# Three-layer product network: layer 2 of chunk 0 summed in two parts, loads and ScalarE reordered, the result added on VectorE

**Profiler page.** How to read it: one execution, slowest core, us unless ns; L and a number is a source line. 1 busy time by engine, 2 the same in 40 slices (tenths; PEclk the granted TensorE clock), 3 DMA queues, 4 the chain that set the end, 5 groups by cost and what they waited for, 6 DMA issues and landing times.

```text
span 492.4 us, 6750 instructions
## 1 busy us (share of the span) xinstructions
PE 482.7 (98%) x2476; PEld 312.8 (64%) x2476; DVE 442.3 (90%) x329; ACT 314.1 (64%) x402; POOL 347.8 (71%) x152
## 2 busy tenths in 40 slices
PE   8997979999999999999999999999999999999998
PEld 3443446676776667677666667766666776766764
DVE  2595999999998999999999999999999999997874
ACT  1326378595866759586675958667595866758340
POOL 1040387987879698787969878796987879698600
PEclk9999999999999999999999999999999999999999
DMA  7999664555636455653546465353556535051000
GB/s 214 254 241 252 171 203 143 183 186 175 182 101 212 120 169 166 182 180 102 204 120 178 156 184 182 105 199 121 172 162 183 187 103 176 1 162 53 0 1 0
DMA packets 23552, 74.95 MB, mean 152 GB/s; under 512 B 4191, under 2 KB 5456, under 8 KB 21472
## 3 DMA queue, kind: packets, MB, share of 16 engines
q1 hardware_dynamic: 22688, 74.13, 50.0%
q10 hardware_dynamic: 832, 0.40, 0.4%
HBM read 74.51 MB, written 0.00 MB: 151 GB/s over the span
## 4 chain that ended last, share of the span: by engine, by line
PE 91%; DVE 3%; ACT 2%; issue 2%; DMA 1%; SPq 1%; DVEq 0%; ACTq 0%
PE acc L677 27%; PE acc L618 18%; PE acc L652 13%; PE acc L653 13%; PE acc L657 13%; PE acc L643 4%; DVE z L322 2%; PE acc L709 1%; PE prev L704 1%; ACT prev L487 1%; DMA fields<-xf 1%; DVE z L313 1%; ACT z_hi L469 0%; ACT prev L480 0%; ACT prev L481 0%
## 5 line engine op out<-in xcount | busy, mean ns | idle before, releaser
L445 POOL TENSOR_TENSOR z_lo<-z,z_hi 128x1024 fp32r<-128x1024 f32 x144 | 340.9, 2392 | 94.1 <-ACT z_hi L469 93.7
L322 DVE TENSOR_TENSOR z<-prev,fields 128x1024 f32<-128x1024 f32 (+2 forms) x224 | 366.5, 1676 | 32.2 <-ACT prev L481 19.5
L469 ACT CAST z_hi<-z 128x1024 fp32r<-128x1024 f32 x144 | 151.0, 1049 | 73.5 <-PE acc L657 41.2
L677 PE MATMUL acc<-z,w_sb 128*64 128x256 f32 x1280 | 141.4, 380 | 0.0
L677 PEld LDWEIGHTS acc<-z,w_sb 128*64 128x64 f32 x1280 | 90.6, 137 | 49.3 <-issue 5.3
L652 PE MATMUL acc<-z_hi,w_hi 128*128 128x512 f32 x288 | 120.7, 419 | 0.4 <-ACT prev L487 0.4
L653 PE MATMUL acc<-z_hi,w_lo 128*128 128x512 f32 x288 | 112.4, 390 | 0.0
L618 PE MATMUL acc<-z,w_sb 120*128 120x512 f32 x224 | 99.1, 592 | 0.0
L657 PE MATMUL acc<-z_lo,w_hi 128*128 128x512 f32 x288 | 89.3, 391 | 2.6 <-POOL z_lo L445 2.6
L487 ACT ACTIVATE prev<-acc,bias_sb 32x512 f32<-32x512 f32 x128 | 82.5, 644 | 2.5
L618 PEld LDWEIGHTS acc<-z,w_sb 120*128 120x128 f32 x224 | 42.4, 190 | 48.1 <-issue 46.5
(11 more groups left out here) (38 smaller groups left out, 66.3 us busy)
## 6 DMA issues: line engine op xcount, KB each, us to landing
shifted<-xs SPq DMA_DIRECT2D x45, 384.0 KB
fields<-xf SPq DMA_DIRECT2D x32, 512.0 KB, 5.2
fields<-xf SPq DMA_DIRECT2D x16, 1024.0 KB, 5.2
fields<-xf SPq DMA_DIRECT2D x32, 256.0 KB, 6.3
shifted<-xs SPq DMA_DIRECT2D x45, 96.0 KB
own<-xs SPq DMA_DIRECT2D x16, 192.0 KB
shifted<-xs SPq DMA_DIRECT2D x15, 192.0 KB
own<-xs SPq DMA_DIRECT2D x16, 48.0 KB
```

The costliest lines, as they stand in the source:

```text
L322: return nc.vector.tensor_tensor(z.rearrange("p (t n) -> p t n", n=CHUNK), prev[:, None, :].to_broadcast([128, b - a, CHUNK]), slot[:, at ...
L445: nc.gpsimd.tensor_tensor(z1_lo[:, slot, :], z1[:, slot, :], z1_hi[:, slot, :].bitcast(fp32), ALU.subtract).then_inc(z1_lo_made, 1)
L469: nc.scalar.copy(z1_hi[:, n % RING1, :], z1[:, n % RING1, :]).then_inc(z1_hi_made, 1)
L677: last = nc.tensor.matmul(acc[H * h:H * (h + 1), :], w2_sb[:, j * H:(j + 1) * H], z2[:, at:at + HALF], start=g == 0 and t == a, stop=g == ...
```

**Timings so far.**

| what | value |
|---|---|
| median of 3 runs | 494.23 us |
| profiled execution: time / span of its trace | 494.22 us / 492.4 us |
| PE (TensorE matmul) busy | 482.7 us, 98% |
| DVE (VectorE) busy | 442.3 us, 90% |
| POOL (GpSimd) busy | 347.8 us, 71% |
| ACT (ScalarE) busy | 314.1 us, 64% |
| DMA moved | 74.95 MB, mean 152 GB/s |
| PE's share of the chain that ended last | 91% |

**Reference program.**

```
prev = x
for w, b in ((w0, b0), (w1, b1), (w2, b2)):        # 128 outputs each
    h = prev.shape[1]                               # 40, 64, 64
    out = einsum('bhd,bmd,ohm->bod', prev, x, w.reshape(128, h, 40)) + b[None, :, None]
    out = relu(out)
    prev = out[:, :64]                              # goes on to the next layer
    direct.append(out[:, 64:])                      # goes to the result
feat = concatenate(direct, axis=1).sum(-1)          # 512 x 192
return feat @ wl.T                                  # 512 x 1
```

**Modification.**

- Opening: 2 warm-up matmuls in place of 4; splits 8 and 9 of chunk 0 and split 2 of chunk 1 are taken in three passes.
- Layer 2 of chunk 0: pieces 0 and 1 (12 tiles) are summed behind layer 0 of chunk 1, ahead of layer 1 of chunk 1; pieces 2 and 3 (8 tiles) behind layer 1 of chunk 1, where turn 1 began with all 20. VectorE's order follows.
- Loads: the weights of layer 2 come in two parts with a semaphore each, the first ahead of the fields of chunk 1; the fields of chunk 2 go ahead of the shifted rows of chunk 3.
- ScalarE: the high part of `w1` ahead of `own_to_psum(1)`; in the opening and turn 1 `direct` behind `side_b`.
- End: the first 480 results are scaled and added on VectorE, one matmul with a column of ones sums the partitions, ScalarE copies them out. The last 32 stay as they were.

```
-WHOLE = {0: tuple(range(SPLITS)), 1: (0, 1, 2, 3), CHUNKS - 1: (5, 8)}
+WHOLE = {0: tuple(range(SPLITS - 2)), 1: (0, 1, 3), CHUNKS - 1: (5, 8)}
-WARM_UPS, WARM_UPS_LATER = 4, 3
+WARM_UPS, WARM_UPS_LATER = 2, 3
...
 # sync (loads)
             for k in range(PAIRS):
                 load_shifted(1, k)
+            for r in range(2):
+                load_weights(sp, w2_sb, w2, H, w2_here[0], 0, r)
             load_fields(1, 0)
...
-            for h in range(2):
-                for r in range(2):
-                    load_weights(sp, w2_sb, w2, H, w2_here, h, r)
-            for c in range(CHUNKS):
+            for r in range(2):
+                load_weights(sp, w2_sb, w2, H, w2_here[1], 1, r)
+            load_own(3)
+            load_fields(2, 0)
+            for k in range(PAIRS):
+                load_shifted(3, k)
+            load_fields(2, 1)
+            for c in range(1, CHUNKS):
...
 # vector
             product2(0, 0)
-            product1(1, 0)
-            product1(1, 1)
-            for c in range(CHUNKS + 1):
+            product2(0, 1)
+            for s in range(5):
+                product1(1, s)
+            sum01(0)
+            product0(2, 0)
+            product0(2, 1)
+            product1(1, 5)
+            product0(2, 2)
+            product0(2, 3)
+            for s in range(6, SPLITS):
+                product1(1, s)
+            product2(0, 2)
+            product2(0, 3)
+            product1(2, 0)
+            product1(2, 1)
+            for c in range(1, CHUNKS):
                 turn(c)
-            dve.wait_ge(y_done, 1)
-            nc.vector.tensor_copy(y_sb[:, 0:B - CB], y_most).then_inc(y_copied, 1)
...
+            nc.vector.tensor_scalar(y_parts[:, :], feat01[:, 0:most], wl_sb[:, 0:1], None,
+                                    ALU.mult).then_inc(y_parts_made, 1)
...
+            nc.vector.scalar_tensor_tensor(y_parts[:, :], feat01[:, CB:B], wl_sb[:, 1:2], y_parts[:, :],
+                                           ALU.mult, ALU.add).then_inc(y_parts_made, 1)
...
+            for h in range(2):
+                rows = slice(H * h, H * (h + 1))
+                of = y_parts[rows, :].rearrange("p (q h b) -> p q h b", h=2, b=CB // 2)[:, :, h, :]
+                nc.vector.scalar_tensor_tensor(
+                    of, feat2[rows, 0:LAST * CB // 2].rearrange("p (q b) -> p q b", b=CB // 2),
+                    wl_sb[rows, 2 + 3 * h:3 + 3 * h], of, ALU.mult, ALU.add).then_inc(y_parts_made, 1)
+            sum2(LAST)
...
 # scalar
-            own_to_psum(1)
             nc.scalar.copy(w1_hi[:, :], w1_raw[:, :]).then_inc(w1_hi_made, 1)
-            evacuate1(0)
-            evacuate0(1)
+            own_to_psum(1)
+            high_part(8)
+            high_part(9)
+            side_a1(0)
+            for quadrant in range(4):
+                side_b1(0, quadrant)
+            direct1(0)
             own_to_psum(2)
+            side_a0(1)
+            for quadrant in range(4):
+                side_b0(1, quadrant)
+            direct0(1)
...
+            act.wait_ge(y_most_done, 1)
+            nc.scalar.copy(y_sb[:, 0:B - CB], y_most).then_inc(y_most_copied, 1)
...
 # tensor
-            for c in range(CHUNKS + 1):
-                if c == 1:
-                    pe.wait_ge(w2_here, 16 * sum(weight_loads(h, r) for h in range(2) for r in range(2)))
+            for g in range(2):
+                sums2(0, g)
+            turn(0)
+            for g in range(2, PIECES):
+                sums2(0, g)
+            for c in range(1, CHUNKS + 1):
                 turn(c)
...
+            pe.wait_ge(y_parts_made, 4)
+            nc.tensor.matmul(y_most, ones[:, :], y_parts[:, :], start=True, stop=True).then_inc(y_most_done, 1)
```

More of the change, by code:

```diff
@@ L107, in cin_kernel @@
         y_sb = direct01[0:1, 0:B]
+        ones = sb("ones", [128, 1])
+        y_parts = sb("y_parts", [128, B - CB])
         w0b_raw = z2[0:P0, 0:T0 * O]
@@ L126, in cin_kernel @@
         w1_here = [[sem(f"w1_here{h}_{r}") for r in range(2)] for h in range(2)]
-        w2_here = sem("w2_here")
+        w2_here = [sem(f"w2_here{h}") for h in range(2)]
         small_here = sem("small_here")
@@ L153, in cin_kernel @@
         feat2_done = sem("feat2_done")
-        y_done = sem("y_done")
-        y_copied = sem("y_copied")
+        ones_made = sem("ones_made")
+        y_parts_made = sem("y_parts_made")
+        y_most_done = sem("y_most_done")
+        y_last_done = sem("y_last_done")
+        y_most_copied = sem("y_most_copied")
+        y_last_copied = sem("y_last_copied")
         y_stored = sem("y_stored")
@@ L288, in _ @@
                     load_fields(c + 2, 1)
-            sp.wait_ge(y_copied, 1)
+            sp.wait_ge(y_most_copied, 1)
             sp.dma_start(out[:, 0:B - CB], y_sb[:, 0:B - CB]).then_inc(y_stored, 16)
-            sp.wait_ge(y_copied, 2)
+            sp.wait_ge(y_last_copied, 1)
             sp.dma_start(out[:, B - CB:B], y_sb[:, B - CB:B]).then_inc(y_stored, 16)
@@ L382, in p2 @@
                 def p2(g):
-                    if c < CHUNKS and (c, g) != (0, 0):
+                    if c < CHUNKS:
                         product2(c, g)
                 p1(2)
-                if c > 0:
-                    p0(0)
-                    p0(1)
+                p0(0)
+                p0(1)
                 p1(3)
                 p1(4)
-                if c == 0:
-                    p0(0)
-                    p0(1)
                 p2(0)
@@ L405, in turn @@
                 p1(9)
-                if c >= 1:
-                    sum2(c - 1)
+                sum2(c - 1)
                 p2(2)
@@ L413, in _ @@
             nc.vector.memset(direct01[:, :], 0.0).then_inc(zeros_made, 1)
+            nc.vector.memset(ones[:, :], 1.0).then_inc(ones_made, 1)
             for i, (a, b) in enumerate(HALVES0):
@@ L427, in _ @@
             product2(0, 0)
-            product1(1, 0)
-            product1(1, 1)
-            for c in range(CHUNKS + 1):
-                turn(c)
-            dve.wait_ge(y_done, 1)
-            nc.vector.tensor_copy(y_sb[:, 0:B - CB], y_most).then_inc(y_copied, 1)
-            dve.wait_ge(y_done, 2)
-            nc.vector.tensor_copy(y_sb[:, B - CB:B], y_last).then_inc(y_copied, 1)
+            product2(0, 1)
[14 more added lines that the diff above has]
+            for c in range(1, CHUNKS):
+                turn(c)
+            dve.wait_ge(small_here, 64)
+            most = B - CB
+            dve.wait_ge(feat01_done, CHUNKS + 1)
+            nc.vector.tensor_scalar(y_parts[:, :], feat01[:, 0:most], wl_sb[:, 0:1], None,
+                                    ALU.mult).then_inc(y_parts_made, 1)
+            dve.wait_ge(y_parts_made, 1)
+            nc.vector.scalar_tensor_tensor(y_parts[:, :], feat01[:, CB:B], wl_sb[:, 1:2], y_parts[:, :],
+                                           ALU.mult, ALU.add).then_inc(y_parts_made, 1)
+            dve.wait_ge(y_parts_made, 2)
+            dve.wait_ge(feat2_done, LAST)
+            for h in range(2):
[5 more added lines that the diff above has]
+            sum2(LAST)
+            dve.wait_ge(y_last_done, 1)
+            nc.vector.tensor_copy(y_sb[:, B - CB:B], y_last).then_inc(y_last_copied, 1)
         @block.gpsimd
@@ L533, in side_b1 @@
                 side_b(1, acc1, prev1, prev1_made, quadrant)
[L535 to L539, removed]
             def evacuate2(q):
@@ L557, in turn @@
                     side_a1(c)
+                if c == 1:
+                    for quadrant in range(4):
+                        side_b1(c, quadrant)
+                    direct1(c)
                 hi(c + 1, 2)
-                if inner:
+                if 1 < c < CHUNKS:
                     direct1(c)
@@ L589, in _ @@
             act.dma_start(wl_sb[:, 0:3], wl).then_inc(small_here, 16)
+            act.dma_start(wl_sb[H:O, 3:6], wl[0:H, :]).then_inc(small_here, 16)
+            act.dma_start(wl_sb[0:H, 3:6], wl[H:O, :]).then_inc(small_here, 16)
             own_to_psum(0)
             load_weights(act, w1_raw, w1, O, w1_here[0][0], 0, 0)
-            act.dma_start(wl_sb[H:O, 3:6], wl[0:H, :]).then_inc(small_here, 16)
-            act.dma_start(wl_sb[0:H, 3:6], wl[H:O, :]).then_inc(small_here, 16)
             act.wait_ge(small_here, 64)
@@ L598, in _ @@
                     act.wait_ge(w1_here[h][r], 16 * weight_loads(h, r))
+            nc.scalar.copy(w1_hi[:, :], w1_raw[:, :]).then_inc(w1_hi_made, 1)
             own_to_psum(1)
-            nc.scalar.copy(w1_hi[:, :], w1_raw[:, :]).then_inc(w1_hi_made, 1)
-            evacuate1(0)
-            evacuate0(1)
+            high_part(8)
[4 more added lines that the diff above has]
+            direct1(0)
             own_to_psum(2)
+            side_a0(1)
+            for quadrant in range(4):
+                side_b0(1, quadrant)
+            direct0(1)
             for c in range(CHUNKS + 1):
                 turn(c)
+            act.wait_ge(y_most_done, 1)
```

(23 more changed lines are left out.)

**After the run.** The kernel now needs 1.2% less time.

The changed kernel takes 488.35 us (median of 4, 487.9 to 489.11) against 494.43 us (494.07 to 495.68): a ratio of 0.9875, 95% interval 0.9858 to 0.9891, about 6.1 us. The profiled executions differ by 5.1 us, 494.22 to 489.11 and span 492.4 to 487.3; the profiled one was the longest of the four.

A forecast was written before the change was run, and what follows sets the result against it. It took VectorE to bound the opening and TensorE to run gapless from about 90 us, with VectorE full too; 494.2 - 4.4 (opening) - 1.3 (tail) = 488.5 us, range 484.5 to 491.5.

The forecast's parts named there:

- the opening: Start of the kernel, where TensorE waits: VectorE's gain of 2.65 us plus 1.8 us from fewer warm-ups, 4.4 us.
- VectorE sets the opening: Before layer 1 of chunk 1: products come in order behind VectorE, so its filled idle gap counts, 2.65 us.
- a danger: Chunk 1: twelve weight loads ahead of its fields land late, VectorE stalls, about 497 us; slower by over 0.2%: 0.05.
- The warm-ups: Kernel start: half the warm-ups let the expansion start about 2.2 us earlier, counted 1.8 us for slower first instructions.
- TensorE's filled gap: Before layer 1 of chunk 1: 12 tiles (5.3 us) fill TensorE's 2.75 us gap; lead beyond VectorE's is waited away in chunk 2.
- The end: Tail: one matmul in place of four, most of the second half and part of the 480-column copy leave the path, about 1.3 us.

The follow-up runs named there:

- the two runs ahead of these: TensorE's and VectorE's order put back in the changed kernel, 495.54 us; the new end alone on the kernel before, 492.86 us.

**Why the prediction was right, and which terms were off.**

The forecast was 488.5 us, a gain of 5.7: 4.4 in the opening, where VectorE stands idle, and 1.3 at the end. Measured were 488.35 us, 6.1 by the medians; the two traces differ by 5.1, of which 3.4 lie in the opening and 1.7 at the end.

**The main cause.** Two parts carry most of it. VectorE's new order together with the new order of the loads, put alone into the kernel before, took 491.95 us against 494.58, ratio 0.9941 (0.9926 to 0.9956); in its trace the last layer 2 sums begin at 467.67 us in place of 470.01, so 2.34 of the 3.39 us that the opening gives. The new end alone took 492.86 us against 495.07, ratio 0.9954 (0.9939 to 0.9969), 1.7 us in its trace. The two ratios make 1.05% of the 1.25% of the whole change. The rest, about 1.0 us by the ratios (within what the intervals leave open) and 3.39 - 2.34 = 1.05 us by the traces, is left for TensorE's order, the warm-ups, ScalarE's order, the earlier loads of `wl` and the three splits that go from fp32 to three passes. It is not split further: no run tells the first three apart by its interval, and the last two were not run. The forecast put those three splits at nothing. By the traces such a split takes TensorE 6 instructions at 0.23 us in place of 4 at 0.43, so all three save it about 1.0 us of work (an estimate), against waits of 0.29 and 0.67 us that two of them bring.

**VectorE sets the opening: right, and incomplete.** The forecast took the gain from VectorE's idle gap of 2.65 us ahead of layer 1 of chunk 1, which a layer 2 product of chunk 0 now fills. The gap is filled; the products of layer 1 behind it come earlier, and with them the low parts that TensorE waits for (four waits with 2.6 us before, one of 0.7 us in the run with VectorE's order and the loads). But VectorE's order alone on the kernel before gave nothing: 495.9 us, ratio 1.0021. VectorE then waited 3.14 us for the fields of chunk 2, which the old order issues from 61.3 us on, behind the shifted rows of chunk 3; ScalarE was held up with it, and TensorE waited 2.42 us for ScalarE, with a low granted clock for 4 us behind that. With the fields issued from 52.7 us on these waits are gone. The order of the loads alone was not run. The forecast read the loads only as a danger, the layer 2 weights ahead of the fields of chunk 1; that danger did not show, and it missed that the new order of the loads is what lets VectorE keep its lead, by the traces through its other move, that of the fields of chunk 2.

**The warm-ups: right in size at their place, wrong as a term of the sum.** The forecast counted 1.8 us for the shorter warm-up: 2.2 for the earlier start, less 0.4 for a slower pace of the first instructions. TensorE does start layer 1 of chunk 0 2.39 us earlier (22.35 to 19.96), and the slower pace did not show: the first eight instructions of the expansion took 3.60 us in both kernels (3.76 with half the warm-ups alone on the kernel before). But on the kernel before, half the warm-ups alone changed nothing that the interval shows (495.48 against 495.21 us, ratio 0.998 to 1.0028), because ScalarE waited until 19.56 us for two small loads that the change issues earlier. And in the changed kernel, putting the warm-ups back cost 0.56 us in the trace at the last layer 2 sums and 1.59 by the medians (489.94 us, ratio 0.9888 beside the 0.9875 of the change, whose intervals overlap). Most of the earlier start is lost by layer 0 of chunk 1, where 0.97 of 2.45 us are left: in the changed kernel ScalarE waits for `w1` until 24.71 us, and the two splits of chunk 0 that now need its low part make TensorE wait 0.29 and 0.67 us.

**TensorE's filled gap: right that it is worth little.** The forecast said that what TensorE is ahead beyond VectorE it waits for in chunk 2, once. By equal work TensorE is 73.75 - 70.92 + 5.33 (the 12 tiles) = 8.16 us ahead at the end of layer 1 of chunk 1, and 3.81 us ahead at layer 0 of chunk 3 (89.94 to 86.13). It waits 2.74 us because only 8 tiles of layer 2 are left to cover ScalarE's evacuation of layer 1, which takes from 72.57 to 77.23 us, and 0.60 and 0.66 us for low parts that begin behind that block; with one high part of ScalarE put ahead of the block these last two waits were gone and the first was 3.72 us. So it is ScalarE's block and not VectorE's order that takes the lead away at this place. With TensorE's order put back alone in the changed kernel, layer 0 of chunk 3 starts at 85.83 us, no later than with the change, and the kernel takes 489.8 us, ratio 0.9892.

**The end: right, a little small.** 1.3 us were counted; the traces show 1.7, and the new end alone on the kernel before 2.3 by the ratio (1.5 to 3.0). The forecast left part of the 480-column copy on the path. With the copy on ScalarE, after one matmul of 0.97 us in place of four, it runs beside the last 32 columns: the last store is issued 1.88 us behind the first matmul of the result, in place of 3.59.

That the sum came out within 0.2 us is partly chance: the opening was counted 1.0 us too high against the traces and the end 0.4 too low, while the median fell 1.0 us more than the traces.

**What to carry to other kernels.**

When an engine's idle gap is filled, look at what that engine needs next and when it is issued: here the order of VectorE and the order of the loads were worth 2.6 us together and nothing when VectorE's was moved alone. What an earlier start of the first engine is worth is read at the next place where a transfer is waited for, and not at the start: here 2.39 us had become nothing there in one kernel, and about 1 us in the other. When a run comes out slower than its waits explain, look at the granted clock behind them before blaming the edit. Work that is moved forward into one gap may have been the cover of another wait; the 12 tiles taken from behind layer 1 left a wait of 2.74 us there.

**What was not expected of the hardware.**

The granted clock of TensorE fell to its lower level (1.2 of 2.4 GHz) behind some of TensorE's gaps and not behind others of the same length. With a gap of 3.36 us ahead of layer 1 of chunk 1 in both, the run with VectorE's order alone and the run with the new order of the loads too show (timelines):

```profile
49.01 8.80 PE L656 MATMUL acc<-z,w_raw 128*128 128x512 f32 x16 [3.36 <-DVE z L322]
```

```profile
49.26 7.11 PE L662 MATMUL acc<-z,w_raw 128*128 128x512 f32 x16 [3.36 <-DVE z L328]
```

The same 16 instructions took 1.7 us more in the first, whose granted clock was 0.59 and 0.55 from 50 to 54 us; it was 1.00 in the second. So a gap costs its length and, in some executions, up to 1.7 us behind it. Part of the spread of the kernel before goes with this: of its 17 executions beside these two runs the 13 with a granted clock of 1.00 over the span took 493.56 to 495.04 us, and the four below 1.00 took 495.49 to 496.87. It is not all of it: in the group beside the two runs ahead of these the shortest, 493.34 us, was at 0.997. The Trainium skill, "TensorE: Matmul & The Clock Gate", Part 1, says that an idle array is throttled to 1.2 GHz and that the number of slow matmuls of the same kernel varies from run to run. The two traces, of two kernels with the same gap, and the executions of the kernel before agree.

Some loads of the fields took longer than their median while the DMA engines were busy. In the changed kernel the four loads issued from 46.2 to 49.5 us landed 9.2 to 17.2 us later, where the profile's medians for loads of these sizes are 5.4 and 6.3 us; the DMA engines' busy share was 1.05 from 46 to 56 us. The 1 MB issued at 67.38 us landed 7.29 us later, where the median is 5.2 us; the share was 0.73 from 67 to 75 us. That the crowding is the reason was not tested.
